# A new order of half-slots for attention, the router and the first loads in a one-core transformer block

### Which function is being tuned?

```python
x = L0_attn_x
x = x + 0.5 * _L0_ffn_ref(_layernorm(x), router_w, gate_w, up_w, down_w)
x = x + _L0_attn_ref(_layernorm(x), Wq, bq, Wk, bk, Wv, bv, Wo, bo, q_gain)
x = x + 0.5 * _L0_ffn_ref(_layernorm(x), router_w, gate_w, up_w, down_w)

# _L0_ffn_ref, x of 2048 rows
probs = jax.nn.softmax(x @ router_w.T, axis=-1)
w = _top_p_weights(probs, TOP_P)          # ranks the 8 probabilities of each row
for e in range(n_exp):
    g = jax.nn.silu(x @ gate_w[e].T)
    u = x @ up_w[e].T
    y = g * u @ down_w[e].T
    out = out + y * w[:, e:e + 1]

# _L0_attn_ref: 16 heads of 16, 4 key heads, RMS norm and rotation of q and k, causal
attn = jnp.einsum('bhqd,bhkd->bhqk', q * scale, k)
attn = jax.nn.softmax(jnp.where(causal, attn, -jnp.inf), axis=-1)
out = jnp.einsum('bhqk,bhkd->bqhd', attn, v).reshape(b, s, d)
return jnp.einsum('bsd,ed->bse', out, Wo) + bo
```

### What was edited?

New tables of half-slots, narrower bank waits, two moved pieces, another order of loads.

The half-slot of each step of a piece is now taken from a table. Some of the numbers differ from before: in `PREP`, the transposes of odd attention tiles, the maxima, the second block's transposes, the router, and the steps within a tile or an item. `s0_read` to `s2_read` now wait only for the earlier pieces that used that bank. The cast of the maxima (`dve_mm`) goes one half-slot behind the last maximum, and the router's two comparisons (`dve_r2b`) two half-slots behind its sums. SyncE issues all first loads, the second one (up) only when X's first four tiles have landed. The maximum of the first down weights moves from ahead of half-slot 0 into half-slot 1, and its scale uses bank YB instead of S1. ScalarE copies the second block's transposes at the head of a half-slot, ahead of tanh.

```diff
-PREP = [-99, 0, 12, 24, 36, 47, 58, 69, 82]
+PREP = [-99, 0, 8, 24, 36, 47, 58, 72, 83]
...
-ATP = by_tile(108, 114, 16, 33)
-QKVP = by_tile(110, 116, 21, BATCH + 3)
-QTP = by_tile(118, 124, 30, BATCH + 12)
-KTP = by_tile(118, 124, 32, BATCH + 12)
-QTP2 = by_tile(125, 136, BATCH + 12, BATCH + 33)
+AT = {'at': (108, 114, 16, 33), 'qkv': (110, 116, 21, 39), 'qt': (117, 124, 30, 48), 'kt': (118, 125, 32, 48), 'q2': (125, 137, 48, 69)}
+MAX0 = (119, 122, 126, 128, 130, 132)
+MAXB = (37, 41, 50, 56, 59, 66)
+OUT = (5, 16)
+FTP0 = (3, 3, 6, 6)
+FIRST_FTP = (99, 102, 104, 109, 152, 152, 161, 161)
+FTP_LATER, ROUTE_LATER = (23, 24)
+ROUTE_FIRST = (0, 11, 112, 162)
+
+A_STEP = {'ax': 3, 'xl': 3, 'bo': 6}
+Q_STEP = {'rb1': 2, 'sq': 2, 'rb0': 2, 'rr': 3, 'r': 4, 'qn': 5, 'qz': 4, 'v': 5, 'qh': 6, 'ql': 6}
+I_STEP = {'eb': 1, 'ea': 1, 'ma': 2, 'ec': 3, 'hb': 2, 'mc': 3, 'ha': 3, 'lb': 3, 'hc': 4, 'la': 5, 'lc': 5, 'pv': 7, 'o': 8}
+R_STEP = {'r1': 1, 'ex': 1, 'r2': 1, 'r2b': 3, 'rank': 3, 'r3': 5}
+F_STEP = {'xn': 1, 'xh': 2, 'xl': 3}
+O_STEP = {'ot': 1, 'mm': 1, 'ad': 2}
+MM_STEP = 2
+W_FIRST = {'mx': 1, 'wt': 2, 'wr': 4, 'wb': 5, 'sc': 5, 'hi': 6, 'lo': 6}
...
-    MAXS += [[120, 122], [126, 128, 130, 132]][t_] if t_ < 2 else [[a_ + 3, a_ + 5], [a_ + 14, a_ + 21, a_ + 23, a_ + 30]][t_ % 2]
+    MAXS += MAX0[part] if t_ < 2 else [FIRST + BATCH * (t_ // 2 - 2) + s for s in MAXB[part]]
...
-OUTP = [FIRST + BATCH * (t // 2 + 1) + (5, 14)[t % 2] for t in range(NT - 2)] + [ITEM[-1] + 9, ITEM[-1] + 13]
+OUTP = [FIRST + BATCH * (t // 2 + 1) + OUT[t % 2] for t in range(NT - 2)] + [ITEM[-1] + 9, ITEM[-1] + 13]
...
-FTP = [-99] * BT + [3 + c for c in range(BT)] + [98 + 3 * c for c in range(BT)] + [FIRST + 14, FIRST + 14, FIRST + 23, FIRST + 23]
+FTP = [-99] * BT + list(FTP0) + list(FIRST_FTP)
...
-ROUTE = [3, 11, 112, FIRST + 25] + [FIRST + BATCH * (2 * b + 2) + 25 for b in range(NB - 1)] + [FTP[-1] + 2]
+ROUTE = list(ROUTE_FIRST) + [FIRST + BATCH * (2 * b + 2) + ROUTE_LATER for b in range(NB - 1)] + [FTP[-1] + 2]
...
         def s1_read(eng, s):
             eng.wait_ge(*L['a_e'].at(before(ITEM, s), 'b'))
             eng.wait_ge(*L['v_mp'].at(before(MAXS, s), 'b'))
             eng.wait_ge(*L['a_ac'].at(before(ATP, s), 'xt'))
-            eng.wait_ge(*L['a_qc'].at(before(QTP, s), 'q'))
-            eng.wait_ge(*L['v_pv'].at(before(ITEM, s, 7), 'rd'))
-            eng.wait_ge(*L['v_ls'].at(before(ROUTE, s), 'ls'))
+            odd = before(QTP[1::2], s)
+            eng.wait_ge(*L['a_qc'].at(2 * odd + 1 if odd >= 0 else -1, 'q'))
+            pv_read(eng, s, (2,))
+            eng.wait_ge(*L['v_ls'].at(before(ROUTE[:3], s), 'ls'))
...
+        def pv_read(eng, s, places):
+            i = max((i for i in range(NI) if i % 4 in places and ITEM[i] + I_STEP['pv'] < s), default=-1)
+            eng.wait_ge(*L['v_pv'].at(i, 'rd'))
...
         def act_slot(eng, s):
+            for f in due(FTP[:2 * BT], s, 1):
+                act_fc(eng, f)
             if s % 2 == 1:
                 act_tanh(eng, (s - 1) // 2)
...
             for n in due(MAXS, s, 1):
                 dve_max(eng, n)
+            for n in due(MAXS, s, MM_STEP):
                 if n in MAXN:
                     dve_mm(eng, MAXN.index(n))
...
-            for r in due(ROUTE, s, 2):
+            for r in due(ROUTE, s, R_STEP['r2']):
                 dve_r2(eng, r)
+            for r in due(ROUTE, s, R_STEP['r2b']):
+                dve_r2b(eng, r)
...
         @block.sync
         def _(eng):
...
+            x_load(0, 0, 2)
+            x_load(1, 2, 4)
+            sp_load(eng, 0, 0)
+
+            eng.wait_ge(s_x[1], 16)
+            sp_load(eng, 1, 0)
+            x_load(2, 4, 8)
+            sp_load(eng, 2, 0)
+            eng.dma_start(RW[:, :, :], d['rw']).then_inc(s_rw, 16)
+            for e in (1, 2):
+                for j in range(3):
+                    sp_load(eng, j, e)
+            for i in (3, 4):
+                x_load(i, (i - 1) * BT, i * BT)
...
         @block.scalar
         def _(eng):
             give_credit(eng, 'a_')
-            for e in range(2):
-                for j in range(3):
-                    if e or j != 1:
-                        eng.dma_start(RAW[e][:, j, :], d[('gate', 'up', 'down')[j]][e]).then_inc(s_w[e][j], 16)
-                if e == 0:
-                    eng.dma_start(RW[:, :, :], d['rw']).then_inc(s_rw, 16)
             for f in range(BT):
                 act_fx(eng, f)
-            for j in range(2):
-                act_fc(eng, 2 * j)
-                act_fc(eng, 2 * j + 1)
-                act_w(eng, 0, j)
+            act_fc(eng, 0)
+            act_w(eng, 0, 0)
+            for f in range(1, BT):
+                act_fc(eng, f)
+            act_w(eng, 0, 1)
...
         @block.vector
...
             dve_mx0(eng, 1)
-            for f in range(BT, BT + 2):
-                dve_f_stats(eng, f)
             dve_wr0(eng, 1)
             dve_scale0(eng, 1)
             dve_lo(eng, 0, 0)
-            for f in range(BT + 2, 2 * BT):
+            for f in range(BT, 2 * BT):
                 dve_f_stats(eng, f)
...
             dve_lo(eng, 0, 1)
-            dve_mx0(eng, 2)
...
         @block.tensor
...
             pe_wt0(eng, 0)
-            for f in range(2):
-                pe_ftp(eng, f, FTP[0])
             pe_wb0(eng, 0)
-            for f in range(2, BT):
+            for f in range(BT - 1):
                 pe_ftp(eng, f, FTP[0])
             pe_wt0(eng, 1)
+            pe_ftp(eng, BT - 1, FTP[0])
             pe_wb0(eng, 1)
```

More of the change, by code:

```diff
@@ L56, with by_tile @@
 ITEM = [FIRST + PER * i for i in range(NI)]
-def by_tile(first, second, even, odd):
+def by_tile(name):
+    first, second, even, odd = AT[name]
     slots = [first, second]
@@ L70 @@
+I_STEP = {'eb': 1, 'ea': 1, 'ma': 2, 'ec': 3, 'hb': 2, 'mc': 3, 'ha': 3, 'lb': 3, 'hc': 4, 'la': 5, 'lc': 5, 'pv': 7, 'o': 8}
[4 more added lines that the diff above has]
+W_FIRST = {'mx': 1, 'wt': 2, 'wr': 4, 'wb': 5, 'sc': 5, 'hi': 6, 'lo': 6}
+ATP, QKVP, QTP, KTP, QTP2 = (by_tile(c) for c in ('at', 'qkv', 'qt', 'kt', 'q2'))
 ATT = [s - 4 for s in ATP]
-QKVP = by_tile(110, 116, 21, BATCH + 3)
@@ L72 @@
-QTP = by_tile(118, 124, 30, BATCH + 12)
-KTP = by_tile(118, 124, 32, BATCH + 12)
-QTP2 = by_tile(125, 136, BATCH + 12, BATCH + 33)
 MAXP, MAXS = ([], [])
 for t_ in range(NT):
-    a_ = FIRST + BATCH * (t_ // 2 - 1)
     MAXP += [(t_, j) for j in range(4 if t_ % 2 else 2)]
-    MAXS += [[120, 122], [126, 128, 130, 132]][t_] if t_ < 2 else [[a_ + 3, a_ + 5], [a_ + 14, a_ + 21, a_ + 23, a_ + 30]][t_ % 2]
+    part = slice(2, 6) if t_ % 2 else slice(0, 2)
+    MAXS += MAX0[part] if t_ < 2 else [FIRST + BATCH * (t_ // 2 - 2) + s for s in MAXB[part]]
@@ L80 @@
 MAXN = [MAXP.index((t, 3 if t % 2 else 1)) for t in range(NT)]
-OUTP = [FIRST + BATCH * (t // 2 + 1) + (5, 14)[t % 2] for t in range(NT - 2)] + [ITEM[-1] + 9, ITEM[-1] + 13]
-FTP = [-99] * BT + [3 + c for c in range(BT)] + [98 + 3 * c for c in range(BT)] + [FIRST + 14, FIRST + 14, FIRST + 23, FIRST + 23]
-FTP += [FIRST + BATCH * (t // 2 + 1) + 23 for t in range(NT - 2)] + [OUTP[-1] + 8, OUTP[-1] + 8]
+OUTP = [FIRST + BATCH * (t // 2 + 1) + OUT[t % 2] for t in range(NT - 2)] + [ITEM[-1] + 9, ITEM[-1] + 13]
@@ L85 @@
+FTP = [-99] * BT + list(FTP0) + list(FIRST_FTP)
+FTP += [FIRST + BATCH * (t // 2 + 1) + FTP_LATER for t in range(NT - 2)] + [OUTP[-1] + 8, OUTP[-1] + 8]
 TILE = [s - 4 - (f % 2 == 0 and f >= 3 * BT) for f, s in enumerate(FTP)]
-ROUTE = [3, 11, 112, FIRST + 25] + [FIRST + BATCH * (2 * b + 2) + 25 for b in range(NB - 1)] + [FTP[-1] + 2]
+ROUTE = list(ROUTE_FIRST) + [FIRST + BATCH * (2 * b + 2) + ROUTE_LATER for b in range(NB - 1)] + [FTP[-1] + 2]
 def due(bases, s, off=0):
@@ L244, in s0_read @@
             eng.wait_ge(*L['a_q2'].at(before(QTP2, s), 'q'))
-            eng.wait_ge(*L['a_fc'].at(before(FTP[:3 * BT], s), 'xs'))
-            eng.wait_ge(*L['v_pv'].at(before(ITEM, s, 7), 'rd'))
+            f = max((f for f in range(3 * BT) if (f % 2 == 0 or f >= 2 * BT) and FTP[f] < s), default=-1)
+            eng.wait_ge(*L['a_fc'].at(f, 'xs'))
+            pv_read(eng, s, (0, 1))
         def s1_read(eng, s):
@@ L263, in s2_read @@
             eng.wait_ge(*L['v_qb'].at(before(QKVP, s), 'qb'))
-            eng.wait_ge(*L['a_qc'].at(before(QTP, s), 'q'))
+            even = before(QTP[0::2], s)
+            eng.wait_ge(*L['a_qc'].at(2 * even if even >= 0 else -1, 'q'))
             eng.wait_ge(*L['a_kc'].at(before(KTP, s), 'k'))
             eng.wait_ge(*L['v_op'].at(before(OUTP, s), 'ad'))
-            eng.wait_ge(*L['a_fc'].at(before(FTP, s), 'xs'))
-            eng.wait_ge(*L['v_pv'].at(before(ITEM, s, 7), 'rd'))
-            eng.wait_ge(*L['v_ls'].at(before(ROUTE, s), 'ls'))
+            f = max((f for f in range(NT + NT) if (f % 2 == 1 if f < 2 * BT else f >= 3 * BT) and FTP[f] < s), default=-1)
+            eng.wait_ge(*L['a_fc'].at(f, 'xs'))
+            pv_read(eng, s, (3,))
+            if before(ROUTE, s) >= 3:
```

(115 more changed lines are left out.)

### What did one profiled run look like?

How to read it: one execution, slowest core, us unless ns; L and a number is a source line. 1 busy time by engine, 2 the same in 40 slices (tenths; PEclk the granted TensorE clock), 3 DMA queues, 4 the chain that set the end, 5 groups by cost and what they waited for, 6 DMA issues and landing times.

```text
span 1200.7 us, 22926 instructions
## 1 busy us (share of the span) xinstructions
PE 1161.9 (97%) x8321; PEld 701.3 (58%) x8321; DVE 817.4 (68%) x1577; ACT 577.9 (48%) x954; POOL 667.5 (56%) x737
## 2 busy tenths in 40 slices
PE   4899999998999999999999999999999999999998
PEld 2455555665556566566566665566665656656655
DVE  6888896668777777577677577677667555554444
ACT  3544544444554554654554555555555454333332
POOL 3545443367477577576676666666655545332232
PEclk9899999999999999999999999999999999999999
DMA  4311210000000000000000000000000000000000
GB/s 176 127 53 53 68 52 1 1 1 2 1 1 2 1 2 1 1 1 2 1 1 1 1 1 2 5 15 1 1 2 1 19 1 2 1 14 5 1 1 19
DMA packets 10108, 19.26 MB, mean 16 GB/s; under 512 B 2192, under 2 KB 6800, under 8 KB 10000
## 3 DMA queue, kind: packets, MB, share of 16 engines
q1 hardware_dynamic: 9136, 15.17, 3.8%
q10 hardware_dynamic: 864, 2.63, 0.6%
HBM read 15.70 MB, written 2.10 MB: 15 GB/s over the span
## 4 chain that ended last, share of the span: by engine, by line
PE 71%; DVE 5%; POOL 4%; issue 2%; ACT 1%; DVEq 0%; ACTq 0%; POOLq 0%
PE YB L302 21%; PE G L283 20%; PE U L283 20%; POOL RR L1125 2%; PE S L438 2%; PE S L464 1%; PE S L479 1%; PE S L370 1%; PE S L414 1%; PE S L416 1%; DVE TS L705 1%; PE S L410 1%; DVE TS L710 1%; POOL HS L1069 1%; DVE MXN L944 1%
## 5 line engine op out<-in xcount | busy, mean ns | idle before, releaser
L1069 POOL TENSOR_TENSOR HS<-TS,HS 128x512 f16<-128x512 f32 x256 | 300.1, 1172 | 411.1 <-ACT HS L538 409.8
L302 PE MATMUL YB<-W,HS 128*128 128x256 f16 x3036 | 374.6, 273 | 13.8 <-DVE X L726 12.8
L283 PE MATMUL G<-XS,W 128*128 128x512 f16 x1536 | 376.7, 381 | 0.6 <-ACT XS L568 0.4
L283 PE MATMUL U<-XS,W 128*128 128x512 f16 x1536 | 375.2, 380 | 0.0
L302 PEld LDWEIGHTS YB<-W,HS 128*128 128x128 f16 x3036 | 293.0, 98 | 90.3 <-DVE X L726 18.3
L705 DVE SCALAR_TENSOR_TENSOR TS<-TS,G 128x512 f32<-128x512 f32 x256 | 175.2, 684 | 227.7 <-ACT TS L531 227.5
L538 ACT ACTIVATE HS<-TS 128x512 f16<-128x512 f32 x256 | 161.1, 629 | 265.0 <-DVE TS L710 262.9
L531 ACT ACTIVATE TS<-G,TSC 128x512 f32<-128x512 f32 x256 | 175.5, 686 | 209.1 <-PE G L283 199.3
L283 PEld LDWEIGHTS U<-XS,W 128*128 128x128 f16 x1536 | 150.7, 98 | 183.1 <-issue 2.8
L283 PEld LDWEIGHTS G<-XS,W 128*128 128x128 f16 x1536 | 147.2, 98 | 133.3 <-issue 3.4
L710 DVE SCALAR_TENSOR_TENSOR TS<-TS,U 128x512 f32<-128x512 f32 x256 | 175.9, 687 | 28.8 <-DVE TS L705 1.4
(11 more groups left out here) (181 smaller groups left out, 877.8 us busy)
## 6 DMA issues: line engine op xcount, KB each, us to landing
room<-in_up SPq DMA_DIRECT2D x4, 512.0 KB, 3.2
out_y<-X SPq DMA_DIRECT2D x16, 128.0 KB, 1.7
X<-in_x SPq DMA_DIRECT2D x3, 512.0 KB, 5.6
room<-in_gate SPq DMA_DIRECT2D x3, 512.0 KB, 3.2
room<-in_down SPq DMA_DIRECT2D x3, 512.0 KB, 3.6
QKT<-in_gate SPq DMA_DIRECT2D x3, 512.0 KB, 3.6
QKT<-in_up SPq DMA_DIRECT2D x3, 512.0 KB, 3.3
QKT<-in_down SPq DMA_DIRECT2D x3, 512.0 KB, 4.1
```

Of the source, the lines that this page charges most:

```text
L283: mm = eng.matmul(bank[:, :], W[:, e, wl, jj, kk * I + m * P:kk * I + (m + 1) * P], flat(XS16[:, b % 2, xl, kk, :, :], 'cq'), start=q == 0 ...
L302: mm = eng.matmul(out, HS[:, j % 2, hl, kk, m * P:(m + 1) * P], W[:, e, wl, 2, kk * D:(kk + 1) * D], start=kk + hl + wl == 0, stop=kk == K ...
L1069: eng.tensor_tensor(HS[:, j % 2, 1, m, :], TS[:, k % 3, :], HS[:, j % 2, 0, m, :], ALU.subtract).then_inc(L['g_lo'].sem, 1)
```

### What were the times without the change?

| | |
|---|---|
| median of 3 runs | 1202.97 us (1202.05 to 1203.33) |
| the profiled execution's own time | 1202.81 us |
| its span | 1200.7 us |
| mean granted TensorE clock | 0.996 |
| TensorE matmuls (PE) | 1161.9 us, 97% of the span, 8321 |
| VectorE (DVE) | 817.4 us, 68% |
| GpSimd (POOL) | 667.5 us, 56% |
| ScalarE (ACT) | 577.9 us, 48% |
| read from and written to HBM | 15.70 MB, 2.10 MB |

### What happened to the run time?

Run time went down by 1.5%.

The changed kernel takes 1184.45 us (median of four, 1184.04 to 1184.87), the kernel before 1202.51 us (1201.90 to 1203.33). The ratio is 0.9849, with a 95% interval of 0.9832 to 0.9866: 18.1 us faster. The forecast was 11.

What follows compares the result with a forecast made beforehand. TensorE, busy 1161.9 of a 1200.7 us span, was taken to set the end, with only 39 us of idling to gain from. The terms 4 + 2 + 3 + 4 - 2 = 11 us gave 1192 us, 8 times in 10 between 1184 and 1199.

Steps and rivals of the forecast that it cites:

- the opening: Before and early in the expert matmuls: earlier first loads, spread transposes and an earlier router gain 4 + 2 + 3 us.
- attention: Attention items: splitting VectorE's queued work and waiting only for the bank in use gives back about 4 us.
- new clashes: Whole kernel: clashes newly made by the moved work, 2 us taken off the gain.
- TensorE sets the end: Whole span: TensorE is busy 1161.9 of 1200.7 us, so only its 39 us of idling can be gained.
- The first gate product: Start of the kernel: earlier gate weights move the first expert matmul from 17.39 to about 13.4 us, -4 us.
- The wait for GpSimd's split of the second block: Opening: spreading the second block's transposes and sending its copies first takes about 2 of 3.8 us.
- The wait of 3.3 us behind the first router passes: Opening: block 0's router starts three half-slots earlier, so TensorE's wait for VectorE's update of X goes, -3 us.
- The slower end: 32 attention items: pieces placed ahead of their inputs cost 0.5 us each, 16 us, about 1210 us; slower given 0.07.

### Why the direction was right and the size was too small

**The main cause.** The kernel is 18.1 us faster mainly because TensorE no longer stands behind VectorE in attention. VectorE works through its queue in order, and the update of X, which frees the one bank of the down product, had other work ahead of it: in each of the three places where the router runs between attention items (the router passes) it cost TensorE 0.8 us behind the router's comparisons and 2.0 us behind the cast of the maxima, 8.3 us in all. With the router, the cast and the steps within a tile put back, and all else changed, the kernel takes 1196.57 us instead of 1184.45. The start of the same matmul at the head of each even half-slot, compared between two traces, puts 7.7 of these 12.1 us in the three passes, 3.6 at the first two attention tiles and 0.8 at the next two; of the 3.6 an estimated 1.7 are a stretch of 3.4 us at half the clock, which the kernel before doesn't have. The opening gives the rest of the gain: put back whole, it costs 5.3 us.

**No single part makes the gain in the passes.** Put back alone, the router costs 1.5 us, the cast 0.8 (within the noise), a tile's steps 4.1; router and cast together 3.8; all three 12.1. In the three passes alone, by the starts of the same matmul, it is 2.0, 0.7 and nothing for the single parts, 3.3 for router and cast, 7.7 for all three. The long stall is where they act together: it was 2.0 us before, at most 0.3 with any one part put back, 0.4 with router and cast, 1.8 with the three; the other two pairs were not run. Moving the router alone in the kernel before already clears it, 6.9 us faster. A reading that fits, argued and not tested by itself: the work ahead of the update of X only has to get shorter than the time between two down products, and each part cuts enough of it. That is why each looks cheap in the passes when it alone is taken out.

**VectorE's work changes its price with its place.** The router's second comparison takes 1.38 us where GpSimd's subtraction of an expert's halves has just begun, and 0.42 where GpSimd is idle. The eight comparisons of this kind cost 9.1 us before and 3.4 after (the rows below, before and after). The Trainium skill, in "SBUF — State Buffer", section "Who interferes with whom", says that a VectorE instruction with two SBUF inputs contends with a GpSimd instruction that reads SBUF, that the contention is an exclusive lock, and that issue order decides who blocks. The trace agrees: the comparison reads its probabilities twice, starts 0.17 us behind a GpSimd operation of 1.27 us, and ends 0.28 us after it.

```profile
L866 DVE TENSOR_TENSOR GT<-PR 128x256 bf16<-128x256 f32 x8 | 9.1, 1138 | 0.0
```

```profile
L893 DVE TENSOR_TENSOR GT<-PR 128x256 bf16<-128x256 f32 x8 | 3.4, 429 | 0.0
```

The change does not remove the clashes, it moves many: the norm's product falls from 20.9 to 8.9 us in 16 instructions, but the second rotation product, now in the same half-slot as GpSimd's squares, rises from 5.2 to 14.8 us. It stands where no down product waits for it.

**Luck in the total.** The forecast was 11 us: 9 from the opening, 4 from attention, 2 off for new clashes, a range of 1184 to 1199 us. The opening gave 3.5 us less than forecast and attention about 9 more. The time of 1184.45 us lies 0.45 us inside the range, and it does so only because these two errors have opposite signs.

**Point by point.**

- That TensorE sets the end and the gain can only come from its gaps: right. Its 8321 matmuls stayed, its busy time fell by 3.9 us, the span by 18.7.
- The first gate product was to come at 13.4 us, 4 us earlier: it came at 13.90, 3.5 us earlier. The gate weights' maximum, which waits for their landing, started 2.6 us earlier (6.47 for 9.07 us), and the work from there to the first gate product took 7.4 us for 8.3. The forecast had given all 4 us to the landing and nothing to the order. It took 3.2 us for the landing, the median of later loads; this one was issued at 1.81 us and its reader started 4.7 us later. With the first loads alone put back the kernel took 1187.22 us, 2.8 more.
- The wait for GpSimd's split of the second block was to shrink by 2 us: it did not, 3.8 us before and 3.7 after.
- The wait of 3.3 us behind the first router passes was to go: it shrank to 1.5 us, and a new one of 1.4 us stands near it. What the forecast did not count is the clock: behind the wait of 3.3 us TensorE was granted 0.51 for 3.5 us (1.0 is full speed), an estimated 1.7 us, and behind the shorter one 1.00. The opening forecast was 9 us, the measured one 5.5.
- Attention was to give back 4 of the 12 us of its waits: it gave about 13, of which 1.0 us lies in an expert's preparation just ahead. This is the step that was most wrong in size. The forecast named the right mechanism, VectorE's queue blocked by casts and comparisons, and then allowed it a third of the recorded waits without looking at which piece made each. Nearly all of them hung on pieces that the change moves. It also took the recorded waits for the whole loss: at a stall recorded as 0.61 us the next down product starts 0.78 us late, since the matmuls' ends are modelled.
- New clashes were to cost 2 us. They came, in two new waits: 1.4 us near 50 us and 1.1 us at 265 us. In the lead of the changed kernel, stage by stage, they don't show, because the stages that hold them still gained 2.0 and 2.9 us.
- The slower end, 0.5 us more in each of 32 attention items, did not come: between router passes the distance of the two kernels stays within 0.4 us.
- The narrower bank waits were counted together with the moves. With the wide waits alone put back the kernel took 1186.84 us, 2.4 more, all of it at the router passes: an item's value product in S1 then waits 0.7 us for the router's sums to leave S2.

### What carries over to other kernels?

In a fixed interleaving of several engines' queues, compare two versions by the start of the same instruction in each: the steps of that difference name the stages, and here they put 8.3 us on three short stretches. Look at what stands in the feeding engine's queue between the last piece that was on time and the one that is waited for; when several pieces share the delay, putting back one at a time can show almost nothing (2.0, 0.7 and 0 us here in the passes, against 7.7 for all three), so put them back together as well. Read the granted clock behind every wait that a change adds or removes. Waits attached to a shared buffer should name its own last users, since a wait on another buffer's user shows only when that user moves.

### What was not expected of the hardware?

- The same comparison of 128x256 elements took 0.42 or 1.38 us, by what GpSimd did beside it, and a cast of 128x16 elements 0.20 us in the kernel with the router alone moved and 0.95 in the kernel before.
- A wait can cost more than itself. In the kernel with a tile's steps alone put back TensorE waited 2.07 us up to 266.9 us, and from 268.1 us it was granted 0.51 for 3.5 us (1.0 is 2.4 GHz, the lower level 1.2); that kernel lost 3.0 us from half-slot 112 to 120. Behind the wait of 1.88 us in the kernel before the clock stayed at 1.00. At the wait of 3.32 us in the opening it fell in all three traces that have that wait, and at the 1.46 us in its place in none of the other eight.
- With the first loads issued in the old order, the gate weights' maximum started between 7.79 and 10.03 us in four traces; with the new order, between 6.40 and 6.60 us in seven. The old order is not only later, it varies more.
